# Weight-times-attention sums on DVE instead of PE, two-byte row keys, self edges as an identity

## The diff under test

Three edits. The sums `W a` leave PE and ACT: DVE makes them from the weight chunks as loaded, with the attention vectors broadcast to 128 partitions, one chunk behind each of the 18 encoder steps. The row marks compare two-byte keys that POOL writes for each bucket from four-byte ones, with the four quarters of a granule innermost in `a1h`. The self edges, marked per bucket by DVE before, are added as an identity when the counts are read back; a product of zeros clears each bucket.

```diff
-        key_t = sb("key_t", [P, 2, GT, NG], F32)
+        key_t = sb("key_t", [P, NG, GT], F32)
+        near_t = sb("near_t", [P, 2, NG, GT], F16)
...
-        cells = sb("cells", [P, BD * SQ], F16)
+        cells_q = sb("cells_q", [P, BD * SQ, GT], F16)
...
-        a1h = sb("a1h", [P, 2 * GT, BD * SQ], BF16)
+        a1h = sb("a1h", [P, 2, BD * SQ, GT], BF16)
...
+                def load_a(l):
+
+                    if l:
+                        sp.wait_ge(w_summed, l * KD)
+                    for k, a in enumerate((a_src_dram, a_dst_dram)):
+                        sp.dma_start(a_bc[:, k, :], a[l:l + 1, :].broadcast_to([128, D])).then_inc(a_in, 16)
...
-                    if b2 < LN_PAIRS:
-                        for m in ((4 * b2 - 2, 4 * b2 - 1, 4 * b2), (4 * b2 + 1,))[k]:
-                            if 0 <= m and m + RING < CHUNKS:
-                                load_chunk(m + RING)
-                            elif m >= 0:
-                                load_first(m + RING - CHUNKS)
+                    m = i - 2 * LN_PAIRS
+                    if 0 <= m < CHUNKS:
+                        if m % KD == KD - 1 and m < CHUNKS - 1:
+                            load_a(m // KD + 1)
+                        if m + RING < CHUNKS:
+                            load_chunk(m + RING)
+                        else:
+                            load_first(m + RING - CHUNKS)
...
-                        keys = key_t[:, k, :, :]
                         pool.wait_ge(bucket_done, b2 * 2 + (k + 1))
-                        pool.tensor_tensor(keys, keys, two_buckets[:, :].unsqueeze(2).broadcast_to([P, GT, NG]), ALU.subtract
+                        pool.tensor_tensor(near_t[:, k, :, :], key_t[:, :, :],
+                                           base[:, bass.ds(b2 * 2 + (k + 2), 1)].unsqueeze(2).broadcast_to([P, NG, GT]), ALU.subtract
                                            ).then_inc(keys_moved, 1)
...
-                    pe.wait_ge(self_ready, b2 * 2 + (k + 1))
                     pe.wait_ge(bucket_copied, b2 * 2 + (k + 1))
-                    pe.matmul(ps_c[:, k, 0:SW], sa1h[:, k, :], sb1h[:, k, 0:SW], start=True, stop=True,
-                              skip_group_check=True).then_inc(self_used, 1)
+                    pe.matmul(ps_c[:, k, 0:SW], nothing[:, 0:BD * SQ], nothing[:, :], start=True, stop=True, skip_group_check=True)
...
-                            last = pe.matmul(ps_c[:, k, 0:SW], a1h[:, at, :].rearrange("p o c -> p (o c)"),
+                            last = pe.matmul(ps_c[:, k, 0:SW], a1h[:, bass.ds(n % 2, 1), :, q].rearrange("p o c -> p (o c)"),
...
-                for b2 in range(LN_PAIRS):
+                with pe.Fori(0, LN_PAIRS) as b2:
                     spans = load_spans(pe, b2)
                     for k in range(2):
-                        if b2:
-                            turn_chunk(4 * b2 - 2 + k)
                         ln["turn_tile"](pe, b2, k, ident)
                     for k in range(2):
                         bucket(b2, k, spans[k])
-                        turn_chunk(4 * b2 + k)
-                sum_chunk(CHUNKS - 1)
-                pe.wait_ge(wa_made, 1)
...
-                    first = bass.ds(b2 * 2 + k, 1)
-                    dve.wait_ge(self_used, b2 * 2 + (k + 1))
                     dve.wait_ge(keys_moved, b2 * 2 + (k + 1))
-                    dve.tensor_scalar(sa1h[:, k, :], cells[0:BD, :], base[0:BD, first], self_key[:, first],
-                                      ALU.add, ALU.is_equal)
-                    dve.tensor_scalar(sb1h[:, k, 0:SW], cols[0:BD, :], self_col[:, first], None,
-                                      ALU.is_equal).then_inc(self_ready, 1)
...
-                        dve.tensor_tensor(a1h[:, bass.ds((m % 2) * GT, GT), :],
-                                          cells[:, :].unsqueeze(1).broadcast_to([P, GT, BD * SQ]),
-                                          key_t[:, k, :, bass.ds(g, 1)].broadcast_to([P, GT, BD * SQ]), ALU.is_equal)
+                        dve.tensor_tensor(a1h[:, bass.ds(m % 2, 1), :, :].rearrange("p o c q -> p (o c) q"), cells_q[:, :, :],
+                                          near_t[:, k, bass.ds(g, 1), :].broadcast_to([P, BD * SQ, GT]), ALU.is_equal)
...
+                def sum_chunk(m):
+
+                    l, c = m // KD, m % KD
+                    slot, count = ring_slot(KD + m)
+                    dve.wait_ge(w_in[slot], count)
+                    dve.wait_ge(a_in, 32 * (l + 1))
+                    if m:
+                        dve.wait_ge(w_summed, m)
+                    for k in range(2):
+                        for h in range(H):
+                            hs = slice(h * C, (h + 1) * C)
+                            last = dve.tensor_tensor_reduce(
+                                out=prod[:, k, hs], in0=w[:, slot, hs], in1=a_bc[:, k, hs], scale=1.0, scalar=0.0,
+                                op0=ALU.mult, op1=ALU.add, accum_out=wa[:, c, l, k * H + h:k * H + h + 1])
+                    last.then_inc(w_summed, 1)
+
                 for b2 in range(LN_PAIRS, REST):
...
                         if q:
                             split(q - 1)
+                        sum_chunk(q)
                 split(NBLK * KD - 1)
...
+                    own = cnt[:, j, j * P:(j + 1) * P]
+                    dve.tensor_tensor(own, own, ident[0:P, 0:P], ALU.add).then_inc(looped, 1)
+                    dve.wait_ge(looped, j + 1)
                     dve.tensor_scalar(far[:, j, :], cnt[:, j, 0:N], 0.0, FAR, ALU.is_equal, ALU.mult)
...
-                    pe.wait_ge(cnt_in[j], PARTED)
+                    pe.wait_ge(looped, j + 1)
```

More of the change, by code:

```diff
@@ L188, in count_and_encode @@
         sb = lambda name, shape, dt: ctx.enter_context(nc.sbuf_tensor(name, shape, dt))
-        two_buckets = sb("two_buckets", [P, 1], F32)
-        key_t = sb("key_t", [P, 2, GT, NG], F32)
+        key_t = sb("key_t", [P, NG, GT], F32)
+        near_t = sb("near_t", [P, 2, NG, GT], F16)
         col_t = sb("col_t", [P, GT, NG], F32)
-        cells = sb("cells", [P, BD * SQ], F16)
+        cells_q = sb("cells_q", [P, BD * SQ, GT], F16)
         cols = sb("cols", [P, SW], F16)
[L194 to L197, removed]
         buck = sb("buck", [NG, NB], F32)
-        base = sb("base", [P, NB], F32)
+        base = sb("base", [P, NB + 2], F32)
         gran = sb("gran", [NG, 2], F32)
@@ L207, in count_and_encode @@
         ranges = sb("ranges", [1, NB], U16)
-        a1h = sb("a1h", [P, 2 * GT, BD * SQ], BF16)
+        a1h = sb("a1h", [P, 2, BD * SQ, GT], BF16)
         b1h = sb("b1h", [P, 2 * GT, SW + 1], BF16)
-        sa1h = sb("sa1h", [BD, 2, BD * SQ], BF16)
-        sb1h = sb("sb1h", [BD, 2, SW + 1], BF16)
+        nothing = sb("nothing", [1, SW], BF16)
         cnt_sb = sb("cnt_sb", [128, 2, SW], F32)
@@ L215, in count_and_encode @@
         w = sb("enc_w", [128, RING, D], F32)
-        wt = sb("enc_wt", [128, 2, KD, 128], F32)
-        a_rows = sb("enc_a_rows", [2 * CHUNKS, 128], F32)
-        a_heads = sb("enc_a_heads", [128, 2 * L, KD * H], F32)
+        a_bc = sb("enc_a_bc", [128, 2, D], F32)
+        prod = sb("enc_prod", [128, 2, D], F32)
+        wa = sb("enc_wa", [128, KD, L, 2 * H], F32)
         wa_hi = sb("enc_wa_hi", [128, KD, L, 2 * H], F32R)
         wa_lo = sb("enc_wa_lo", [128, KD, L, 2 * H], F32R)
-        score_sb = sb("enc_score_sb", [SCORES, N], F32)
         bias = sb("enc_bias", [128, KD], F32)
@@ L233, in count_and_encode @@
         padded = sem("enc_padded")
[L234 to L240, removed]
+        a_in = sem("enc_a_in")
+        w_summed = sem("enc_w_summed")
         wa_hi_made = sem("enc_wa_hi_made")
@@ L265, in count_and_encode @@
         keys_moved = sem("keys_moved")
-        self_ready = sem("self_ready")
-        self_used = sem("self_used")
+        nothing_made = sem("nothing_made")
         bucket_done = sem("bucket_done")
@@ L281, in count_and_encode @@
         score_cols = ln["turn"][0:P, 1, 1, 0:NT * SCORES]
-        wa_sums = acc[:, 1, 256:256 + CHUNKS * 2 * H]
+        score_sb = prod.rearrange("p a d -> p (a d)")[0:SCORES, 0:N]
         def ring_slot(n):
@@ L306, in load_chunk @@
                     else:
-                        sp.wait_ge(w_turned, m - RING + 1)
+                        sp.wait_ge(w_summed, m - RING + 1)
                     sp.dma_start(w[:, slot, :], wg_dram[m // KD, m % KD * 128:(m % KD + 1) * 128, :]).then_inc(w_in[slot], 16)
@@ L313, in load_first @@
                     if c < RING:
-                        sp.wait_ge(w_turned, CHUNKS - RING + c + 1)
+                        sp.wait_ge(w_summed, CHUNKS - RING + c + 1)
                     else:
@@ L317, in load_first @@
                     sp.dma_start(w[:, slot, :], wg_dram[0, c * 128:(c + 1) * 128, :]).then_inc(w_in[slot], 16)
+                def load_a(l):
[3 more added lines that the diff above has]
+                        sp.dma_start(a_bc[:, k, :], a[l:l + 1, :].broadcast_to([128, D])).then_inc(a_in, 16)
```

(47 more changed lines are left out.)

## What the kernel has to compute

```python
N, E, D, H, C = (1250, 40000, 768, 4, 192)
...
    loops = jnp.arange(N)
    src = jnp.concatenate([edge_index[0], loops])
    dst = jnp.concatenate([edge_index[1], loops])        # dst arrives sorted
    x1 = relu(layernorm(x) @ W_ah + b_ah)
...
def gat_conv(x, src, dst, W, a_src, a_dst, b):           # once for each of 3 layers
    h = (x @ W).reshape(N, H, C)
    as_n = (h * a_src).sum(-1)
    ad_n = (h * a_dst).sum(-1)
    e = leaky_relu(as_n[src] + ad_n[dst], 0.2)
    ...                                                  # softmax over each dst, weighted sum of h[src]
```

## Where the time went without the edit

| | us |
|---|---|
| median of 3 runs | 1776.21 (1774.38 to 1780.17) |
| profiled execution, time | 1780.47 |
| profiled execution, span | 1778.7 |
| PE busy | 1421.0 (80%) |
| DVE busy | 1126.6 (63%) |
| ACT busy | 485.6 (27%) |
| POOL busy | 196.3 (11%) |

### Profiler output for the unedited kernel

One profiled execution on the slowest core, in us unless ns is written; L12 is line 12 of the kernel. 1 busy time (PEld: TensorE's weight loads), 2 busy tenths in 40 slices (PEclk: granted clock), 3 DMA queues, 4 the chain that ended last, 5 costly groups with the idle time before them and its releaser, 6 DMA issues. The chain is left out here.

```text
span 1778.7 us, 24379 instructions
## 1 busy us (share of the span) xinstructions
PE 1421.0 (80%) x7577; PEld 1270.7 (71%) x7578; DVE 1126.6 (63%) x2217; ACT 485.6 (27%) x877; POOL 196.3 (11%) x299
## 2 busy tenths in 40 slices
PE   2888888866699975999999994799995227778875
PEld 1456666524699975999999994799993116677765
DVE  7655478673599956999899891523324679254542
ACT  2011111112122123555545542422212200233421
POOL 2000011110000000000000001200000400344443
PEclk9966699865899997999999997799995655899997
DMA  6012100016544329562122214731104302254442
GB/s 174 25 43 77 56 23 25 28 47 166 158 154 130 101 82 218 137 159 79 50 72 79 64 31 131 221 82 53 53 1 141 107 0 78 83 188 154 158 142 70
DMA packets 81629, 170.75 MB, mean 96 GB/s; under 512 B 16134, under 2 KB 45094, under 8 KB 80038
## 3 DMA queue, kind: packets, MB, share of 16 engines
q1 hardware_dynamic: 56792, 113.79, 22.0%
q10 hardware_dynamic: 18746, 32.72, 6.6%
q0 software_dynamic: 6000, 23.05, 3.9%
HBM read 125.98 MB, written 49.99 MB: 99 GB/s over the span
## 5 line engine op out<-in xcount | busy, mean ns | idle before, releaser
L1140 PE MATMUL at_acc<-at_h,at_q 125*125 125x193 f32 x2400 | 396.6, 329 | 29.4 <-DVE at_q L1096 18.0
L1140 PEld LDWEIGHTS at_acc<-at_h,at_q 125*125 125x125 f32 x2400 | 395.7, 189 | 30.3 <-issue 18.3
L1047 ACT ACTIVATE at_e<-at_e,src_score 125x1250 f32<-125x1250 f32 x120 | 160.6, 1338 | 183.1 <-DVE at_e L1084 182.9
L1084 DVE SCALAR_TENSOR_TENSOR at_e<-at_d_bc,src_score 125x1250 f32<-125x1250 f32 x120 | 181.7, 1516 | 28.1 <-DMA at_d_bc<-dd_dram 28.1
L1096 DVE SCALAR_TENSOR_TENSOR at_q<-at_e,at_cntt 125x1250 f32<-125x1250 f32 x120 | 174.6, 1456 | 6.5 <-DMA at_cntt<-cntt_dram 5.9
L912 DVE CUSTOM_DVE_ANT_0 pj_junk<-as_bc,far 125x1250 bf16<-125x1250 f32 x120 | 166.9, 1457 | 14.4 <-PEq L723 14.4
L404 PE MATMUL ps_c<-b1h,a1h 125*128 x476 | 130.9, 361 | 38.6 <-DVE b1h L649 30.2
L644 DVE TENSOR_TENSOR a1h<-cells,key_t 125x512 f16 x119 | 83.1, 698 | 88.1 <-PE ps_c L404 82.6
L404 PEld LDWEIGHTS ps_c<-b1h,a1h 125*128 x476 | 47.4, 105 | 119.8 <-issue 107.9
L649 DVE TENSOR_SCALAR b1h<-cols,col_t 125x313 f16 x476 | 115.0, 304 | 0.0
L1303 PE MATMUL mx_acc<-mx_w_hi,mx_emb_hi 128*125 128x384 f32 x360 | 94.5, 344 | 2.2 <-DVE mx_y L1259 1.1
(11 more groups left out here) (308 smaller groups left out, 2514.5 us busy)
## 6 DMA issues: line engine op xcount, KB each, us to landing
ex_w<-in_w_dram SPq DMA_DIRECT2D x16, 1152.0 KB, 6.6
at_d_bc<-dd_dram SPq DMA_DIRECT2D x12, 1093.8 KB
h_dram<-pj_ht ACTq DMA_DIRECT2D x30, 337.8 KB
agg_dram<-at_agg SPq DMA_DIRECT2D x12, 840.0 KB
mx_a_in<-agg_dram ACTq DMA_DIRECT2D x30, 336.0 KB
enc_w<-in_W_dram SPq DMA_DIRECT2D x24, 384.0 KB, 3.1
mx_w<-in_W_out_dram SPq DMA_DIRECT2D x18, 384.0 KB, 3.8
at_h<-h_dram ACTq DMA_DIRECT2D x2, 3377.5 KB
```

The costliest lines, as they stand in the source:

```text
L1047: act.activation(e[:, T % EB, :], e[:, T % EB, :], ACT.Exp, bias=src_score2[:, l, i, h:h + 1]).then_inc(e_made, 1)
L1084: dve.scalar_tensor_tensor(out=e[:, T % EB, :], in0=d_bc[:, n % 2, 0, :], scalar=src_score[:, l, i, h:h + 1], in1=d_bc[:, n % 2, 1, :], op ...
L1140: last = pe.matmul(acc[:, bank(n, b), o * CH:(o + 1) * CH], q[:, T % QB, j * P:(j + 1) * P], h_sb[:, (l * NT + i) * H + h, :], start=(i == ...
```

## Timing with the edit

New time over old: 0.971, so faster.

The kernel with the change takes 1725.25 us (median, 1722.28 to 1730.04) against 1777.28 us before; the ratio is 0.971, 95% interval 0.968 to 0.974. The profiled execution took 1727.26 us with a span of 1725.5 us.

The account below looks back on a forecast made before the run. PE was taken to bound the kernel ahead of the encoder. Gains of 57 us there and 8 in the last twelve buckets, less 12 in the encoder and 1 for the identity, gave 52 us: 1724 us, between 1695 and 1754.

Parts of the forecast that it names:

- Ahead of the encoder: 72 us off PE, 15 given back, 57 gained: Before the encoder: 18 chunk pieces leave PE, some 72 us; DVE's exposed normalising and low parts take back 15, leaving 57.
- The encoder: 12 us longer: 18 encoder steps: DVE work of 127 us against some 126 us now; waits, broadcasts and a cooler PE add 12 us.
- DVE becomes the pacer: Encoder steps: granules, splits and 50 us of sums give DVE 127 us, so DVE sets the pace.
- The row marks may halve: Row marks on DVE: their 698 ns may halve if two-byte operands run faster.
- The twelve last buckets: 8 us shorter: Twelve last buckets: mark, multiply, copy and split run nearly in series, so shorter marks save 8 us.
- The identity: 1 us lost: Count tiles: adding the identity to each costs about 1 us.
- The way to end slower: Encoder: sums of 0.9 us each or PE's lower clock add some 80 us, about 1790 us; chance of slower 0.05.

## Looking back

### Why the prediction was right, and where a step of it was off

The forecast was 1724 us and the time is 1725.25 us. The main cause is the one it named: the chunk work of transposes and sums that stood between buckets on PE ahead of the encoder. With the sums alone moved to DVE the kernel took 1741.64 us in place of 1775.69, and the stretch ahead of the encoder (from DVE's first row mark to the encoder's first product on PE) fell from 180.4 to 118.9 us; with the lighter marks alone it took 1763.90 us and that stretch only fell to 174.9 us.

That the total came out so near is in part luck. Ahead of the encoder 63.9 us came back and not 57, in the last twelve buckets 2.3 us and not 8, and these two misses nearly cancel.

**Ahead of the encoder: 72 us off PE, 15 given back, 57 gained.** The 72 us hold: PE's lines for the sums and the transposes of chunks in this stretch before the change make 72.7 us of busy time.

```profile
L439 PE MATMUL enc_acc<-enc_a_heads,enc_wt 128*128 128x8 f32 x216 | 45.5, 346 | 7.5 <-ACT enc_wt L523 5.2 <-issue 2.3
L431 PE MATMUL enc_acc<-ident,enc_w 128*128 128x128 f32 x108 | 27.2, 425 | 0.3 <-issue 0.3
```

Measured 63.9 us gained. The part given back was smaller, about 8 us. The trace shows 6.2 us of it: PE now waits some 1.55 us for a normalised tile at each of the four later pairs of tiles, which it did not before (0.0 us in the stretch behind the first tile). PE's line for the transposes of tiles after the change, in that stretch (15.9 us of its idle time is the wait for the first tile):

```profile
L135 PE MATMUL ln_turn<-ident,ln_xn 125*128 125x125 f32 x60 | 13.7, 418 | 22.1 <-DVE ln_xn L127 22.1
```

**The encoder: 12 us longer.** Measured 11.6 us, but the parts differ and their errors cancel. The forecast put DVE's work in these steps at 127 us and added 12 us for waits, broadcasts and a cooler PE; measured, DVE was busy for 113.4 us and idle for 22.8 us. (The window by which it judged DVE's load, 230 to 375 us, held 34 us of the last buckets; in the encoder itself DVE was busy for 92.3 of 124.6 us before, about the same share.) A sum was put at 0.35 us and 50 us in all. The sums follow one another every 0.28 us, which alone would make 41 us. DVE's timeline of the changed kernel:

```profile
224.49 0.35 DVE L615 CUSTOM_DVE_ANT_0 enc_prod<-enc_w,enc_a_bc 128x192 f32<-128x192 f32 x1
224.77 0.08 DVE L615 DVE_READ_ACCUMULATOR2_ANT enc_wa<- 128x1 f32 x1
224.77 0.35 DVE L615 CUSTOM_DVE_ANT_0 enc_prod<-enc_w,enc_a_bc 128x192 f32<-128x192 f32 x1
```

The Trainium skill, "VectorE: DVE Perf Modes", in its section on the errata, gives 58 cycles and one for each element at 0.96 GHz; as an estimate from that page 192 elements take 0.26 us, close to the pace of 0.28 us here and below the 0.35 us of a single record. But in 15 of the 18 chunks one sum is held up by a key move on POOL and takes about 0.87 us (last section), so that a chunk takes 2.8 us there and 2.3 us in the other three. All sums together fill 49.4 us of DVE's time, as its busy time for their line alone shows (first after the length); their 60.8 us of records overlap and overstate the cost.

```profile
148.00:288.00 140.00, 49.45 (x288) 0.91 0.27 83
```

So the forecast's 50 us came out, by luck: each sum was put too long, and the hold-ups of some 8 us were not foreseen. "DVE becomes the pacer" holds for a part of the steps: DVE stood idle for less than 0.4 us in 7 of the 18, and for 0.5 to 4.3 us in the other 11. With each sum made a second time the encoder grew by 32.7 us for 42.1 us more of DVE, which was then busy for 155.6 of 168.9 us. The lighter marks are worth 9.4 us in the encoder beside the sums (145.6 to 136.2 us), where the granted clock differed too (0.85 and 0.92), and 5.2 us without them.

**The row marks may halve.** Their records fell from 698 to 435 ns, and the next instruction now starts 0.34 us behind one in place of 0.61. The Trainium skill, "VectorE: DVE Perf Modes", section "What auto-detection actually checks", says that an operation with two sources runs at double rate if every tensor is of 16 bits with unit steps; the trace agrees, with a key operand that is broadcast in a middle dimension. With four-byte keys in the same layout the median mark took 691 ns in place of 424 and the kernel 1731.84 us, 6.6 us more, so it is the width of the keys that makes the marks short.

**The twelve last buckets: 8 us shorter. This step failed.** They became 2.3 us shorter (4.4 us with the marks alone), though DVE's busy time there fell from 48.9 to 37.6 us. The prediction took the marks for a link of a serial chain. Where a granule follows another in its bucket, PE's loop mostly sets the pace: four products in 1.48 us and 0.44 us until the next granule's. In the later half of this stretch such granules began 1.86 to 2.00 us apart before the change and 1.88 to 2.23 us after. DVE only stood idle longer. DVE's waits ahead of the row marks in this stretch (who for whom, us in total, times, longest; "issue" is time in which the profile shows nothing that the engine waited for), first before, then after:

```profile
DVE a1h L644 <- issue: 1.4, 5, 0.7
DVE a1h L644 <- PE ps_c L404: 1.2, 3, 0.6
```

```profile
DVE a1h L578 <- issue: 6.4, 11, 1.1
DVE a1h L578 <- PE ps_c L396: 5.3, 6, 1.5
```

9.1 of the 11.3 us that DVE saved came back as idle time, 4.1 us of them as waits for PE. The same pace rules the first, longest bucket: a granule starts every 1.92 us before (first fence) and after (second fence), timelines of DVE and PE, with the idle time ahead of the mark grown from 0.38 to 0.65 us. The clock does not set this pace: the granted clock was 1.00 there before (40 to 60 us) and 0.50, the lower level of 1.2 GHz, after (50 to 62 us).

```profile
46.64 0.69 DVE L644 TENSOR_TENSOR a1h<-cells,key_t 125x512 f16 x1 [0.38 <-PE ps_c L404]
...
48.56 0.69 DVE L644 TENSOR_TENSOR a1h<-cells,key_t 125x512 f16 x1 [0.38 <-PE ps_c L404]
...
48.70 1.48 PE L404 MATMUL ps_c<-b1h,a1h 125*128 x4 [0.44 <-issue]
```

```profile
51.50 0.42 DVE L578 TENSOR_TENSOR a1h<-cells_q,near_t 125x512 f16 x1 [0.64 <-PE ps_c L396]
...
53.42 0.42 DVE L578 TENSOR_TENSOR a1h<-cells_q,near_t 125x512 f16 x1 [0.65 <-PE ps_c L396]
...
57.43 1.48 PE L396 MATMUL ps_c<-b1h,a1h 125*128 x4 [0.44 <-issue]
```

With the sums alone the last twelve buckets took 70.0 us, with the marks alone 64.2 us, with both 66.3 us. Of the 2.1 us between the last two, the high and low split of the sums, which now stands at the head of this stretch, takes 0.5 us on DVE, and PE's score products took 13.1 us in place of 12.0 us; the rest is not shown.

**The identity: 1 us lost.** From the start of the last row mark to the first step of the projection the time went from 53.1 to 51.8 us, so no loss is seen: an addition takes 0.29 us and DVE waits for the count tiles there anyway (24.4 us in all).

**The way to end slower** (144 sums of 0.9 us each, or PE at its lower clock through the encoder) did not come about: a sum takes 0.28 us of DVE's time, 15 of the 144 took about 0.87 us, and the granted clock in the encoder was 0.92 in place of 0.94.

The projection's first step starts 56.5 us earlier (405.4 against 461.9 us); the span as a whole is 53.2 us shorter. The 3.3 us between lie in stages that the change does not touch: what follows that step took 1316.8 us before, 1320.1 us after, and 1317.3 to 1320.0 us in the four other traces.

### What to carry to other kernels

Work that stands between two links of a chain on the engine that paces it is worth most of its time when it leaves: with the sums alone moved, the stretch ahead of the encoder lost 61.5 us for 72.7 us of such work. On the engine that takes it, the price depends on the idle time there: the sums raised DVE's busy time in the encoder by 38.8 us and cost 16.8 us there, and the same sums again raised it by 42.1 us and cost 32.7 us. Making an operation shorter pays in stages where its engine sets the pace; with the lighter marks alone DVE was busy for 47.5 us less between its first row mark and its last, and the kernel gained 11.8 us.

### What the runs showed of the hardware that was not expected

POOL's key move and DVE's sums slow one another. In 15 of the 18 chunks one sum takes about 0.87 us in place of 0.35, and each time a key move on POOL overlaps it; no other sum is that long. The key move takes 0.72 us where DVE does nothing beside it, and 0.72 to 0.94 us beside the sums. Timeline of the kernel after:

```profile
225.61 0.35 DVE L615 CUSTOM_DVE_ANT_0 enc_prod<-enc_w,enc_a_bc 128x192 f32<-128x192 f32 x1
225.61 0.93 POOL L362 TENSOR_TENSOR near_t<-key_t,base 125x320 f16<-125x320 f32 x1 [5.94 <-PEq L401]
...
225.88 0.87 DVE L615 CUSTOM_DVE_ANT_0 enc_prod<-enc_w,enc_a_bc 128x192 f32<-128x192 f32 x1
```

That is about half a microsecond a chunk, some 8 us of DVE's time in all. Row marks meet the same: with the marks alone, 13 of 119 took 0.64 to 0.96 us in place of 0.43, each beside a key move. Why they collide was not tried.
